# Three layers in one block with interleaved boundaries, and another order at the attention's beginning

### Which function is being tuned?

```python
x = x + _L0_cond_ref(x, mask, idx, valid, u_prev, Wq, bq, Wk, bk, Wv, bv, Wo, bo)   # attention, 16 heads of 16
#   lam = 10*exp(-5*u_prev); dense softmax with a prior where lam < 1, else softmax over 32 gathered keys
x = x + _L1_cond_ref(x, tau_ctx, tau_raws, Wg, bg, Wn1, bn1, Wn2, bn2, blend, Wsoma, ..., Wout, gamma, beta)
#   ctx = ema(x); gated = x*sigmoid([x, ctx]@Wg.T + bg); 32 decaying traces of gated*mod, blended;
#   gate, soma, Wout, layer norm
x = x + _L2_cond_ref(x, expert, W1, b1, W2, b2, We, be)
#   h = gelu(x@W1 + b1); concat(h@W2 + b2, h@We[expert] + be[expert])
x = x + _L3_cond_ref(x, key, key, braak_embed, stage)
#   softmax((x + embed[stage])@key.T) @ value
```

### Which lines change?

All three layers are put into one block. Each layer no longer opens a block, but returns a program for each engine; those of the second and third layer are generators that `yield` at chosen places, and the layer before calls `next(then)` at chosen places, so that each engine's instructions of two layers are interleaved at a boundary. Since SBUF and PSUM of one layer are used again by the next, the meeting at the end of a block is replaced by explicit waits on the last users of each region (`before.projected_all`, `mixed_all`, `gates_all`, `banks_free`, ...), and tiles are declared in another order, so that those taken first lie over tiles freed first. Nothing changes inside the hardware loops' bodies.

```diff
+        with nc.Block() as block:
...
+            @block.tensor
+            def _(pe):
+                last = final.tensor(pe)
+                second = trace.tensor(pe, last)
+                attention.tensor(pe, second)
+                finish(second)
+                finish(last)
```

The attention's beginning, and what its last batch now holds:

```diff
@@ gpsimd: the memsets of st and v_pad begin after VectorE's steps on the indices
+        pool.wait_ge(g_step, INDEXED)
...
         low_weight(1, wk_lo, wk, wk_hi)
-        low_xs(1, 1)
         low_weight(2, wv_lo, wv, wv_hi)
         for n in range(2):
             for i in range(2):
                 low_part(n, n, i)
+            if n == 0:
+                low_xs(1, 1)
@@ vector: counts and their complement ahead of mix and mask
+        dve.wait_ge(hot_mm, C * K_SPARSE)
+        dve.tensor_copy(cnt[:], ps_v[:]).then_inc(set_up, 1)
+        dve.wait_ge(set_up, COUNTED)
+        dve.tensor_scalar(absent[:], cnt[:], 0.0, NEG, ALU.is_equal, ALU.mult).then_inc(set_up, 1)
...
-        dve.wait_ge(hot_mm, C * K_SPARSE)
-        dve.tensor_copy(cnt[:], ps_v[:]).then_inc(set_up, 1)
-        dve.wait_ge(set_up, COUNTED)
-        dve.tensor_scalar(absent[:], cnt[:], 0.0, NEG, ALU.is_equal, ALU.mult).then_inc(set_up, 1)
...
+        next(ahead_steps)
+        next(ahead_steps)
@@ vector, body of a batch (maxi is false for the last one)
+                if g in (2, 5) and not maxi:
+                    next(ahead_steps)
@@ scalar: the DMAs that place the complement, ahead of batch 1's parts
+        for name in TRACE_TABLES:
+            act.dma_start(ahead.tiles[name][:], trace_source(t, name)).then_inc(ahead.d_tab, 16)
...
+        whole_q(0)
+        whole_k(0)
+        high_parts(0, 0)
+        high_xs(1, 1)
+        act.wait_ge(zero, 6)
+        values(0, 0)
         place_absent()
+        whole_q(1)
+        whole_k(1)
+        high_parts(1, 1)
@@ tensor
         pe.wait_ge(w_lo_done, 1)
+        pe.wait_ge(set_up, CAST)
+        count(0)
         project_q(0, 0)
         pe.wait_ge(w_lo_done, 2)
         project_k(0, 0)
-        pe.wait_ge(set_up, CAST)
-        count(0)
```

The first boundary. In the attention's programs after its last batch:

```diff
@@ tensor
         batches(pe, body)
+        next(then)
         mix_values(NB - 1, 1, GROUPS - 2)
         mix_values(NB - 1, 1, GROUPS - 1)
+        next(then)
         for n in (NB - 2, NB - 1):
             for m in range(C):
                 project_out(n, n % 2, m)
+            if n == NB - 2:
+                next(then)
@@ vector
         weigh(NB - 1, 1, GROUPS - 1)
-        ahead_steps = trace_vector(dve, ahead)
-        next(ahead_steps)
+        next(then)
         normalize(NB - 2, 0)
-        next(ahead_steps)
         reciprocal(NB - 1)
-        next(ahead_steps)
+        next(then)
         normalize(NB - 1, 1)
-        next(ahead_steps)
```

and the trace layer's VectorE program, whose eight products of a row of weights became one instruction and whose rounding went to ScalarE (`steps_high`):

```diff
-        context(0)
-        dve.wait_ge(pe_set, 1)
-        link(dve.tensor_copy(w_rep[:], pY[:, 0]))
-        for lag in range(STEP):
-            link(dve.tensor_scalar(w_lag[:, lag], w_rep[:], power[:, lag:lag + 1], None, ALU.mult))
-        link(dve.tensor_copy(w_st[:], w_lag[:]))
-        low = slice(2 * TRACES, 3 * TRACES)
-        link(dve.tensor_tensor(w_st[low], w_lag[low], w_st[low].bitcast(F32), ALU.subtract))
-        dve.wait_ge(w_hi, 5)
-        link(dve.tensor_tensor(wout_p[1][:], wout[:], wout_p[0][:].bitcast(F32), ALU.subtract))
-        dve.sem_inc(set_done, 1)
+        def spread_weights():
+
+            dve.wait_ge(pe_set, 1)
+            link(dve.tensor_copy(w_rep[:], pL[0][:, 0]))
+            dve.tensor_tensor(w_lag[:], w_rep[:].unsqueeze(1).to_broadcast([P, STEP, D]), power[:].unsqueeze(2).to_broadcast([P, STEP, D]),
+                              ALU.mult).then_inc(early_done, 1)
...
+        before.projected_all(dve)
+        before.added(dve, NB - 3)
+        context(0)
+        spread_weights()
+        yield
+        before.mixed_all(dve)
+        dve.wait_ge(ahead.d_in, 16 * len(TRACE_SMALL + TRACE_WEIGHTS))
+        modulation(0, 0)
+        gating(0, 0)
+        low_steps()
         context(1)
-        gating(0, 0)
-        modulation(0, 0)
-        loop(dve, body)
+        yield from loop(dve, body)
```

```diff
@@ third stage, sync
+        before.early_free(sp)
         sp.dma_start(w1[:], t["w1"].rearrange("(k p) e -> p k e", p=P)).then_inc(d_w1, 16)
...
+        before.gates_all(sp)
+        sp.dma_start(w2[:], t["w2"].rearrange("(k p) e -> p k e", p=P)).then_inc(d_w2, 16)
+        load_expert(0, 0)
+        load_expert(1, 1)
@@ third stage, tensor
-        for r in range(ROUNDS):
-            hidden(0, 0, r)
-        pe.wait_ge(w_lo, 2)
-        loop(pe, body)
+        before.banks_free(pe, "pA")
+        pe.wait_ge(w_lo, 1)
+        hidden(0, 0, 0)
+        yield
+        before.banks_free(pe, "pL0")
+        hidden(0, 0, 1)
+        before.banks_free(pe, "pL1")
+        hidden(0, 0, 2)
+        yield
+        before.banks_free(pe, "pS")
+        hidden(0, 0, 3)
+        yield from loop(pe, body)
```

More of the change, by code:

```diff
@@ L158, in members, with projected_all, mixed_all, added @@
         return half, cc, 2 * half + cc, chunk
-    block = ctx.enter_context(nc.Block(no_gpsimd_drain=True))
-    @block.sync
-    def _(sp):
+    def projected_all(eng):
+        eng.wait_ge(proj_v, NB)
+        for half in d_stack:
+            eng.wait_ge(half[1], STACK_DMAS * landed(NB - 1, 1))
+        eng.wait_ge(s_done, NB * GROUPS)
+        eng.wait_ge(t_done, 2 * (NB - 1) * GROUPS)
+    def mixed_all(eng):
+        eng.wait_ge(pv_done, NB * GROUPS)
+    def added(eng, count):
+        eng.wait_ge(x1_done, count)
+    def banks_free(eng, which):
+        if which == "rows":
+            eng.wait_ge(red_done, NB * GROUPS)
+        elif which == "columns":
+            eng.wait_ge(exp_done, 2 * NB * GROUPS)
+        elif which == "values":
+            eng.wait_ge(raw_done, 2 * NB)
+        else:
+            eng.wait_ge(delta_done, NB)
+    handover = Attended(projected_all, mixed_all, added, banks_free)
+    def sync(sp):
         sp.dma_start(idx_i[:], t["idx"].rearrange("(k p) j -> p k j", p=P)).then_inc(d_idx, 16)
@@ L381, in _ @@
         batches(pool, body)
-        for half in range(2):
-            denominators(NB - 1, 1, half)
+        denominators(NB - 1, 1, 0)
+        next(then)
+        denominators(NB - 1, 1, 1)
         residual(NB - 3)
@@ L609, in body @@
                     projected(n - 2)
+                if g == 4 and not maxi:
+                    next(ahead_steps)
+                if g in (3, 6) and not maxi:
+                    next(then)
         act.wait_ge(set_up, LAM)
@@ L1002, in trace_layer @@
     pA = ps("pA", [P, C, S])
+    pL = [ps(f"pL{i}", [P, C, S]) for i in range(2)]
     pB = ps("pB", [P, 2, S])
     pS = [ps(f"pS{i}", [P, 2, D]) for i in range(2)]
-    pL = [ps(f"pL{i}", [P, C, S]) for i in range(2)]
     pY = ps("pY", [P, C, S])
@@ L1029, in rows, with is_batch, gates_all, lags_all @@
         return w[:].rearrange("p c s -> p (c s)")
-    block = ctx.enter_context(nc.Block())
     def loop(eng, body):
-        body(0, 0, True, False, True)
-        body(1, 1, True, True, True)
+        yield from body(0, 0, True, False, True)
+        yield from body(1, 1, True, True, True)
         with pairs(eng, 2, NB - 2) as n:
-            body(n, 0, True, True, True)
-            body(n + 1, 1, True, True, True)
-        body(NB - 2, 0, True, True, False)
-        body(NB - 1, 1, False, True, False)
-    @block.gpsimd
-    def _(pool):
+            yield from body(n, 0, True, True, True)
+            yield from body(n + 1, 1, True, True, True)
+        yield from body(NB - 2, 0, True, True, False)
+        yield from body(NB - 1, 1, False, True, False)
+    def is_batch(n, which):
+        return isinstance(n, int) and n == which
+    def gates_all(eng):
+        eng.wait_ge(wg_done, C * NB)
+        for done in (gated_done, modst_done, dec_done):
+            eng.wait_ge(done, NB)
+        eng.wait_ge(soma_mm, NB - 1)
+        eng.wait_ge(st_done, 4 * (NB - 1))
+        eng.wait_ge(lag_done, STEP * (NB - 1))
+        eng.wait_ge(inner_done, (STEP - 1) * (NB - 1))
+    def lags_all(eng):
+        eng.wait_ge(soma_mm, NB)
+        eng.wait_ge(lag_done, STEP * NB)
+        eng.wait_ge(sw_done, 4 * NB)
+    def states_all(eng):
+        lags_all(eng)
+        eng.wait_ge(yin_done, 2 * NB)
+        eng.wait_ge(ytr_done, NB)
+        eng.wait_ge(temp_done, NB)
+    def temporal_all(eng):
+        eng.wait_ge(templo_done, NB)
+    def gate_all(eng):
+        eng.wait_ge(gate_mm, NB)
+    def added(eng, count):
+        eng.wait_ge(x2_done, count)
+    def banks_free(eng, which):
+        done, count = {"pA": (gtev_done, NB), "pL0": (prod_done, STEP * NB - 1), "pL1": (prod_done, STEP * NB), "pS": (sw_done, 4 * NB),
+                       "pB": (scaled_done, NB), "pY": (tho_done, NB), "pZ": (normed_done, NB)}[which]
+        eng.wait_ge(done, count)
+    def early_free(eng):
+        eng.wait_ge(early_done, 2)
```

(120 more changed lines are left out.)

434 lines of the change are left out of this document (264 added, 170 removed).

### What did one profiled run look like?

The page is one execution under the profiler, slowest core; times in us unless marked ns, Lnnn a source line. Parts: engine busy times, 40 slices in busy tenths (PEclk is TensorE's granted clock), DMA queues, the critical chain, the costliest instruction groups (busy, mean ns, idle before and its releaser), DMA issues. The chain is left out here.

```text
span 1950.9 us, 44118 instructions
## 1 busy us (share of the span) xinstructions
PE 1814.3 (93%) x14926; PEld 1462.5 (75%) x14926; DVE 1486.1 (76%) x2206; ACT 1194.9 (61%) x2493; POOL 711.0 (36%) x690
## 2 busy tenths in 40 slices
PE   4899999999999995999999999999749999999997
PEld 4566666666666653788888888888649999999997
DVE  6888998899889996878787878787526666666664
ACT  2677777777777764466666666666535555555553
POOL 5255555555555544333333333334101111111111
PEclk9999999999999996999999999999969999999998
DMA  3233333333333331000000000000031222222221
GB/s 101 92 121 125 110 119 119 124 114 115 122 121 116 114 95 46 1 1 0 0 0 0 0 0 0 0 0 0 1 97 58 80 88 74 73 73 78 86 78 47
DMA packets 104946, 126.25 MB, mean 65 GB/s; under 512 B 27840, under 2 KB 70464, under 8 KB 104896
## 3 DMA queue, kind: packets, MB, share of 16 engines
q1 hardware_dynamic: 86912, 102.72, 16.3%
q0 software_dynamic: 17408, 22.61, 3.7%
q10 hardware_dynamic: 576, 0.26, 0.1%
HBM read 56.54 MB, written 9.44 MB: 34 GB/s over the span
## 5 line engine op out<-in xcount | busy, mean ns | idle before, releaser
L445 DVE TENSOR_REDUCE a_top<-a_s 128x4 f32<-128x1024 f32 x256 | 309.7, 1211 | 75.6 <-PE a_s L708 68.6
L561 ACT ACTIVATE a_e<-a_t 128x512 f32<-128x512 f32 x512 | 276.1, 590 | 134.5 <-PE a_t L722 133.9
L455 DVE SCALAR_TENSOR_TENSOR a_e<-a_e,a_w_t 128x1024 f32<-128x1024 f32 x256 | 316.1, 1236 | 4.7 <-ACT a_e L561 4.7
L1818 ACT ACTIVATE c_hid<-c_pH,c_b 128x256 f32<-128x256 f32 x256 | 107.4, 471 | 189.5 <-PE c_pH L1881 189.1
L1058 POOL TENSOR_TENSOR b_decayed<-b_scratch,b_mod_t 128x1024 f32<-128x1024 f32 x64 | 124.1, 1962 | 206.5 <-ACT b_mod_t L1276 206.5
L737 PE MATMUL a_v<-a_e,a_v_pad 128*32 128x256 f32 x2048 | 165.4, 396 | 23.7 <-DVE a_e L455 20.9
L1442 PE MATMUL b_pS<-b_gated_t,b_decayed 128*128 128x256 f32 x768 | 183.3, 389 | 1.5 <-issue 0.2
L1881 PE MATMUL c_pH<-c_x_hi,c_w_hi 128*128 128x256 f32 x512 | 151.0, 295 | 22.3 <-DVE c_w_lo L1783 22.1
L703 PE MATMUL a_s<-a_absent,a_eye 64*128 64x512 bf16 x1024 | 156.8, 385 | 7.3 <-DMA a_absent<-b_bl_rep 5.4
L1696 POOL TENSOR_TENSOR c_w2b_lo<-c_we,c_w2b_hi 128x512 fp32r<-128x512 f32 x32 | 54.6, 1707 | 290.0 <-ACT c_w2b_hi L1811 290.0
L1442 PEld LDWEIGHTS b_pS<-b_gated_t,b_decayed 128*128 128x128 f32 x768 | 142.0, 192 | 24.1 <-issue 7.0
(11 more groups left out here) (273 smaller groups left out, 5447.1 us busy)
## 6 DMA issues: line engine op xcount, KB each, us to landing
a_st<-a_split SPq DMA_DIRECT2D x384, 128.0 KB, 2.1
b_wsoma<-in_xT SPq DMA_DIRECT2D x32, 256.0 KB, 3.7
x_all<-in_xT SPq DMA_DIRECT2D x32, 256.0 KB, 3.7
a_r_rep<-a_r_rows POOLq DMA_DIRECT2D x64, 128.0 KB, 3.7
c_we<-in_we SPq DMA_DIRECT2D x32, 256.0 KB, 2.8
c_key_t<-in_keyT SPq DMA_DIRECT2D x32, 256.0 KB, 3.2
c_value<-in_key SPq DMA_DIRECT2D x32, 256.0 KB, 2.7
out<-c_y POOLq DMA_DIRECT2D x32, 256.0 KB, 3.2
```

What stands on the lines that cost most here:

```text
L445: dve.tensor_reduce(top[:, qc, half].rearrange("p (r j c) -> p r j c", r=2, j=2)[:, :, cc], ps_s[g % 2][:], AX.X, ALU.max)\
L455: dve.scalar_tensor_tensor(out=buf[:], in0=buf[:], scalar=BIG, in1=w_t[par][:, kc].unsqueeze(1).to_broadcast([P, 4, S]), op0=ALU.min, op1= ...
L561: act.activation(e[g % E_BUFS][:, 2 * r:2 * r + 2], ps_t[r][:], ACT.Exp).then_inc(exp_done, 1)
L1818: ins = act.activation(hid[r % 2][:, i], pH[r][:, i], ACT.Gelu, bias=b1[:, 2 * r + i:2 * r + i + 1])
```

### How long did it take before?

| | before |
|---|---|
| time, median of 3 runs | 1950.69 us (1947.42 to 1953.83) |
| profiled execution | 1952.55 us |
| its span | 1950.9 us |
| busy: TensorE / VectorE / ScalarE / GpSimd | 93% / 76% / 61% / 36% of the span |
| first score matmul of the attention (L703) | at 43.77 us |
| last matmul of the attention (L769) | begins at 761.68 us |
| trace layer, first instruction / first matmul of its batch loop (L1469) | 764.94 / 785.21 us |
| trace layer, last instruction (L1064) | begins at 1420.37 us |
| third stage, first instruction / first matmul (L1881) / first of its batch loop (L1895) | 1431.12 / 1441.38 / 1453.28 us |

### Faster or slower?

Run time went down by 1.5%.

| | before | after |
|---|---|---|
| time, median | 1950.49 us of 4 runs (1947.42 to 1953.83) | 1923.06 us of 4 runs (1921.67 to 1923.96) |
| ratio | | 0.9849, 95% interval 0.9838 to 0.9861 |
| profiled execution, its span | 1950.9 us | 1922.2 us |

What follows compares the result with a forecast made beforehand. TensorE was taken to be at or near its limit within layers, so only the start and two boundaries could shrink: 4 + 24 + 28 = 56 us, 1950.7 - 56 = 1895 us, range 1875 to 1918.

Steps and rivals of the forecast that it cites:

- the second boundary: Trace layer to third stage, 1410 to 1453 us: 34 us of room at full clock, 28 us counted as gain.
- 22.1 us wait for rounded weights: Between trace layer and third stage: one TensorE wait for the first weights, to be loaded and rounded earlier.
- Steady stretches keep their lengths: Inside the three layers: hardware loops' bodies are unchanged and TensorE is at or near its limit, so no change in length.
- worst case: Whole kernel: interleaved programs stall one another and new tile addresses slow loops one per cent, near 1960 us; slower 0.04.
- The start: Kernel's beginning, up to the first scores: earlier complement and earlier ScalarE DMAs should give 4 us.
- ScalarE issues its DMAs before batch 1's parts. That should give 4 us: Before the first scores: this order, with VectorE making the complement before mix and mask, gives 4 us.
- a wait of 5.4 us: Before the first scores: they wait this long for the DMAs of the complement; 4 us was to be won.
- The first boundary: Attention to trace layer, 740 to 785 us: 30 us to win at full clock, 24 us counted.
- now runs beside the trace layer's first batch: Attention's tail, a chain of small DMAs, overlaps the next layer's beginning; part of the 24 us counted.
- way to a slower time: In-order engines: an early next-layer piece waiting for an SBUF region holds the tail behind it; with slower loops, near 1960 us.
- The eight row products: Trace layer's setup: products of 8.33 us become one instruction; part of the 24 us counted between attention and trace layer.

### Why was the prediction half right?

**The main cause of the measured outcome** is the second boundary: from the second to last batch of the trace layer to the second batch of the third stage 73.1 us pass instead of 98.6, a gain of 25.5 us out of a span that is 28.7 us shorter. With the third stage's programs kept behind the trace layer's, nothing mixed, this stretch takes 85.2 us and the kernel 9 us more: the one block with early loads gives 13.4 us, the mixing 12.1. The forecast counted 28 us for it, from TensorE's idle time and low clock and the 22.1 us wait for rounded weights. This step held, 2.5 us too large.

**"Steady stretches keep their lengths" held for two of three.** The attention's loop has 21.6 us for a batch in both. The trace layer's is 0.6 us longer in all. The third stage's loop, which is all TensorE, has 15.39 us for a batch against 15.29, 3.0 us in all: the kernel before, with only the third stage's tiles put in the new order, has 15.39 too. The forecast put a slower loop by new addresses into its worst case only, and at one per cent; it was 0.7 per cent of one loop.

**The start was forecast 4 us shorter and came out 5.1 us longer** (43.77 to 48.85 us for the first scores). Part of this is scatter: two profiles with the old start have the attention's last batch at 725.2 and 727.7 us, five with the new one at 728.0 to 730.6, so that the averages lie 3.2 us apart. The failed step is "ScalarE issues its DMAs before batch 1's parts. That should give 4 us". The issue of four DMAs holds ScalarE's in-order queue for 2.68 us, and the bias on batch 1's q, then its k and low parts and the masks of batch 0 wait behind it. TensorE waits 3.5 us for ScalarE's bias on q, and the next twelve matmuls then run at the low clock level, 2.9 us instead of 1.7. With these DMAs put back alone the first scores come 3.8 us earlier, the attention's last batch begins at 725.1 us, as before the change, and the kernel takes 1918.4 us instead of 1923.1, though TensorE waits 5.8 us for the complement again. With the counting matmuls put back alone it takes 1921.75 us, so their new place in front of the first projections costs little. The forecast took a wait of 5.4 us, the last on the path, for one that could be shortened by 4, without asking what came next behind it: in the kernel before GpSimd had the masks ready only 0.4 us before the scores began (the masks ran from 42.76 to 43.37 us, the scores began at 43.77), so 0.4 us was all that this wait could give.

**The first boundary was forecast at 24 us and gave 12.4** (12.4 to 14.5 in four profiles with the same code there). The mixing was rightly named as what gives it: from the attention's last batch to the trace layer's second blended sum 85.0 us pass instead of 97.4, and with nothing mixed 98.7, the kernel then taking 16 us more than with it. The failed step is the size, "I count 24 us", in particular that the attention's tail "now runs beside the trace layer's first batch" at no price. The room was also mis-sized: TensorE's busy times of 9.84 and 8.92 us at granted clocks of 0.70 and 0.59 are 12 us of work at full clock by the forecast's own working, not 15; that leaves more room, so it does not explain a gain that came out smaller.

The shortfall of 11.6 us has two parts. Up to the first lag matmul (the first that needs the trace layer's rounded lag weights) 19.1 us were won and not 24: TensorE waits there 3.8 and 2.4 us for GpSimd's roundings and 3.7 us for VectorE's gating. The first of these roundings takes 2.49 us beside VectorE's row products, 0.50 before. In batches 0 and 1 6.7 us were given back. Of these 5.2 lie in batch 0, which takes 23.0 us instead of 17.8; with no attention mixed in it still takes 21.5. Rounding of weights and the context of batch 1, finished ahead of the loop before, are now done inside it; that is seen in the order of work, but what each piece costs was not measured. The 1.5 us of batch 1 are mostly scatter of the clock: two profiles with the same code have 19.8 us, against 19.5 before.

Two delays were tried. The attention's last spreading DMA, on GpSimd, stands behind the trace layer's work and goes out 12.0 us after the one before it instead of 2.3, so that its values come into the middle of batch 0. This is near to what the forecast had as its way to a slower time, a tail held behind an early piece of the next layer; here it was held by that layer's work itself and not by a wait for a region of SBUF, and TensorE waits 1.3 us for it. And the last piece of the setup, a VectorE subtraction, stands behind the gating and beside GpSimd's products, where it takes 3.24 us. With the subtraction moved ahead of the gating alone it takes 2.28 us and nothing is won (ratio 0.9847 against 0.9849), as TensorE then waits 3.6 us for the attention's last values. With both moved the stretch to the second sum is 81.6 us, 1.3 to 3.4 us shorter than in the four profiles. So the two are shown for that much; what holds the other 8 us of the 24 (97.4 less 81.6 is 15.8) stays open but for the waits named above.

The eight row products made into one won almost nothing by themselves: in the run without mixing, which has them as one, the first lag matmul comes 57.4 us after the last batch begins, 2.6 us earlier than before, and the second blended sum 1.3 us later than before. GpSimd's low parts, for which TensorE waits 6.1 us in that run, and the gating, 3.7 us, were the next chain behind VectorE's setup.

**The sum.** Forecast: 4 + 24 + 28 = 56 us. In the traces: -5.1 + 12.4 - 0.6 + 25.5 - 3.0 - 0.6 = 28.6 us. The overestimate is 9 us at the start, 12 at the first boundary, 2.5 at the second and 4 in the loops and the end; each of the first two is by itself more than the 5 us by which the time lies above 1918 us, the upper end of the forecast's range.

### What carries over to other kernels?

Before pricing a wait that is to be removed, look for what arrives next: the wait is worth only its lead over the second latest input of the same instruction. A piece of the next stage that is put into an in-order queue between two links of a DMA chain makes the chain as long as that piece; keep a tail's short DMA issues ahead of the long work, and do not put DMA issues on an engine ahead of work that the critical chain waits for. When large elementwise work on VectorE is moved beside GpSimd's, read both durations again. When tiles are moved in SBUF or PSUM, read the period of an unchanged loop again.

### What did the runs show of the hardware?

The places of tiles changed the duration of TensorE's matmuls for the experts' output product: a median of 280 to 283 ns, with the same instructions, and 15.287 to 15.387 us for a batch, which has 116 of TensorE's matmuls and transposes. The hidden products hardly changed (means of 282 and 283 ns before, 283 with the tiles moved, for two of their three kinds). Which tile or which address does it was not tried.

At the start, VectorE's small casts also show who works beside them. In the kernel before they ran during GpSimd's memsets, in the changed kernel ahead of them; VectorE's timelines of before and of after:

```profile
3.52 1.08 DVE L404 CAST b_blend_t<-a_idx_i 128x64 f32<-128x64 int32 x1 [3.52 <-DMA a_val_u<-in_valid]
```

```profile
4.04 0.20 DVE L436 CAST b_blend_t<-a_idx_i 128x64 f32<-128x64 int32 x1 [4.04 <-DMA a_val_u<-in_valid]
```

Five such steps took from 3.52 to 9.27 us before and from 4.04 to 5.19 after. It brought nothing by itself: GpSimd's memsets, now later, end at 14.7 us, and GpSimd begins the first rounded weights at 14.77 us, 14.51 before. In the kernel before GpSimd waited there for ScalarE's part of the rounding, done at 14.35 us; in the changed one that part is done at 12.94 us, and the memsets hold GpSimd for another 1.8 us.
